# First loads of an eight-core diffusion block: small columns and the unit matrix on ScalarE's queue, weights straight behind the input on SyncE's, four dummy products

## The diff under test

Six small loads leave SyncE's queue and are issued at the head of ScalarE's program: the columns of b_k, b_q and b_v, the unit matrix, and the two halves of c. SyncE issues the input of lane 0, w_q, w_k and the first third of wmod one behind the other. The dummy products are four, not five. The counts that the semaphores wait for stay the same.

```diff
-    WARM = 5
+    WARM = 4
...
             load_x(0)
             wmod_v = wmod.rearrange("(c p) n -> p c n", p=P)
-            sp.dma_start(ident[:], ident_in).then_inc(qk_loaded, 16)
-            sp.dma_start(bqkv_col[:, 0], col(b_q)).then_inc(qk_loaded, 16)
-            sp.dma_start(wk_more[:, :, D], col(b_k)).then_inc(qk_loaded, 16)
             for m, w in enumerate((w_q, w_k, w_v, w_out)):
                 sp.dma_start(wk_more[:, :, 0:D] if m == 1 else attn_st[:, m], w.rearrange("(c p) d -> p c d", p=P)).then_inc(qk_loaded if m < 2 else vo_loaded, 16)
                 if m == 1:
-                    for c in range(C):
-                        sp.dma_start(c_T[:, c], c_in[:, chunk(c)].rearrange("b p -> p b")).then_inc(mod_in_loaded, 16)
                     sp.dma_start(wmod_st[:, :, 0:2 * D], wmod_v[:, :, 0:2 * D]).then_inc(mod_in_loaded, 16)
-                    sp.dma_start(bqkv_col[:, 2], col(b_v)).then_inc(vo_loaded, 16)
...
         @block.scalar
         def _(act):
 
+            def column(dst, b, loaded):
+                act.dma_start(dst, b.rearrange("(c p) -> p c", p=P)).then_inc(loaded, 16)
+
+            column(wk_more[:, :, D], b_k, qk_loaded)
+            act.dma_start(ident[:], ident_in).then_inc(qk_loaded, 16)
+            for c in range(C):
+                act.dma_start(c_T[:, c], c_in[:, chunk(c)].rearrange("b p -> p b")).then_inc(mod_in_loaded, 16)
+            column(bqkv_col[:, 0], b_q, qk_loaded)
+            column(bqkv_col[:, 2], b_v, vo_loaded)
             act.wait_ge(mod_in_loaded, MOD_IN)
             act.activation(silu_c, c_T, ACT.Silu).then_inc(silu_ready, 1)
```

## The program it belongs to

```python
def reference(x, w_q, b_q, ..., c, wmod):          # x (16, 512, 256), c (16, 256), wmod (256, 6*256)
    mod = (_silu(c) @ wmod).reshape(16, 6, 1, -1)
    sa, ca, ga, sb, cb, gb = (mod[:, j] for j in range(6))
    ...                                            # gates ga, gb kept away from zero
    h = _layernorm(x, axis=-1) * (1 + ca) + sa
    q = einsum('bsd,ed->bse', h, w_q) + b_q        # likewise k and v
    attn = softmax(einsum('bqd,bkd->bqk', q, k) / 16, axis=-1)
    x = x + ga * (einsum('bsd,ed->bse', attn @ v, w_out) + b_out)
    h = _layernorm(x, axis=-1) * (1 + cb) + sb
    x = x + gb * ffn(h)    # two layers: windowed attention of 8 heads, then a gated MLP of 682
    return x
```

## Where the time went without the edit

| | |
|---|---|
| time before, median of 3 runs | 422.46 us (419.45 to 431.55) |
| the profiled execution's own time | 422.1 us |
| its span on the slowest core (core 0) | 420.3 us |
| spans of cores 1 to 7 | 415.2, 413.8, 415.5, 414.8, 416.3, 414.9, 418.5 us |
| mean granted TensorE clock, cores 0 to 7 | 0.972, 0.992, 0.986, 0.982, 0.984, 0.978, 0.988, 0.984 |
| TensorE matmul busy | 393.0 us, 93% of the span |
| VectorE, ScalarE, GpSimd busy | 71%, 52%, 41% |

### One profiled run, no edit

How to read it: one execution, slowest core, us unless ns; L and a number is a source line. 1 busy time by engine, 2 the same in 40 slices (tenths; PEclk the granted TensorE clock), 3 DMA queues, 4 the chain that set the end, 5 groups by cost and what they waited for, 6 DMA issues and landing times.

```text
span 420.3 us, 7004 instructions; the slowest of 8 cores (413.8 to 420.3 us)
## 1 busy us (share of the span) xinstructions
PE 393.0 (93%) x2424; PEld 304.7 (73%) x2424; DVE 299.1 (71%) x893; ACT 219.5 (52%) x543; POOL 170.8 (41%) x188
## 2 busy tenths in 40 slices
PE   8899999898789999999999899999999998998896
PEld 3866875676458877776888677768886775787794
DVE  3314977979998689758949878698589767834543
ACT  1144413443898246469962644798347376833320
POOL 1000558765103999403505768033159600000490
PEclk9579999999789999999999999999999998999999
DMA  6854311000100030000042000006000000000011
GB/s 174 294 121 100 122 63 50 1 2 5 48 0 8 15 130 29 0 1 2 2 142 64 5 2 0 0 2 170 18 9 2 1 0 2 2 12 9 6 51 50
DMA packets 22195, 17.96 MB, mean 43 GB/s; under 512 B 9932, under 2 KB 20112, under 8 KB 22160
## 3 DMA queue, kind: packets, MB, share of 16 engines
q1 hardware_dynamic: 22160, 17.52, 13.9%
HBM read 14.37 MB, written 2.10 MB: 39 GB/s over the span
## 4 chain that ended last, share of the span: by engine, by line
PE 56%; DVE 20%; POOL 6%; DMA 5%; ACT 5%; issue 4%; SPq 1%; DVEq 0%; POOLq 0%; ACTq 0%
PE bank L976 10%; PE bank L998 9%; PE bank L868 5%; PE bank L852 5%; PE bank L884 4%; PE bank L935 4%; PE bank L805 4%; DMA half_shift<-f 4%; DVE share_b L1442 2%; PE bank L717 2%; POOL rn L1724 2%; DVE share_b L1421 2%; DVE ss L1404 2%; ACT share_a L1119 2%; DVE share_b L1419 2%
## 5 line engine op out<-in xcount | busy, mean ns | idle before, releaser
L805 PE MATMUL bank<-wqkv_sb,hTq 128*128 128x512 f32 x288 | 72.8, 401 | 1.5 <-DVE share_b L1421 1.0
L976 PE MATMUL bank<-hTf,w_sb 128*128 128x512 f32 (+1 forms) x330 | 66.7, 353 | 3.4 <-DVE hTf L1395 1.5
L1119 ACT ACTIVATE share_a<-share_a,lowest 128x256 f32<-128x256 f32 (+1 forms) x128 | 60.4, 476 | 11.6 <-DVE lowest L1454 11.4
L805 PEld LDWEIGHTS bank<-wqkv_sb,hTq 128*128 128x128 f32 x288 | 52.7, 188 | 15.7 <-DVE share_b L1421 3.1
L976 PEld LDWEIGHTS bank<-hTf,w_sb 128*128 128x128 f32 x330 | 52.5, 189 | 14.3 <-DVE hTf L1395 3.1
L1454 DVE CUSTOM_DVE_ANT_0 share_a<-bank,mask 128x256 f32<-128x256 f32 (+1 forms) x128 | 44.2, 384 | 12.9 <-PE bank L852 12.4
L1724 POOL TENSOR_TENSOR rn<-ss,minus_half 128x16 f32<-128x16 f32 x16 | 46.9, 2930 | 1.3
L1467 DVE TENSOR_SCALAR share_a<-share_a,rs 128x256 f32<-128x256 f32 (+1 forms) x128 | 42.0, 370 | 2.3
L868 PE MATMUL bank<-ident,share_a 128*128 128x128 f32 x224 | 37.2, 289 | 5.6 <-ACT share_b L1129 3.3
L868 PEld LDWEIGHTS bank<-ident,share_a 128*128 128x128 f32 x224 | 25.4, 144 | 19.1 <-issue 11.2
L1609 POOL TENSOR_TENSOR rstd<-mv,eps_t 128x2 f32<-128x2 f32 (+1 forms) x12 | 2.4, 196 | 90.4 <-DVEq L1552 67.3
(11 more groups left out here) (180 smaller groups left out, 753.0 us busy)
## 6 DMA issues: line engine op xcount, KB each, us to landing
w_st<-in_L_ffn_wqkv_dram SPq DMA_DIRECT2D x2, 1536.0 KB, 11.1
w_st<-in_L_ffn_w_dram SPq DMA_DIRECT2D x4, 640.0 KB, 4.0
w_sb<-in_L_ffn_w_dram SPq DMA_DIRECT2D x2, 640.0 KB
x<-in_L_attn_x_dram SPq DMA_DIRECT2D x2, 512.0 KB, 7.3
share_a<-in_L_wmod_dram SPq DMA_DIRECT2D x1, 1024.0 KB, 13.3
x_spill<-x SPq DMA_DIRECT2D x2, 512.0 KB, 3.1
attn_wT<-in_L_ffn_wo_dram SPq DMA_DIRECT2D x2, 512.0 KB, 4.8
w_st<-x_spill SPq DMA_DIRECT2D x2, 512.0 KB, 5.3
```

The costliest lines, as they stand in the source:

```text
L805: last = pe.matmul(ps[j][:], hTq[:, a, c, tile(t)], wqkv_sb[:, b, c, j * INNER:(j + 1) * INNER], start=(n == 0), stop=(n == len(TERMS) - 1))
L976: last = pe.matmul(w1_bank(o, k)[:, 0:width], w1_sb[:, b, q, at:at + P], hTf[:, a, q, tokens], start=(n == 0), stop=(n == len(TERMS) - 1))
L1119: act.activation(keys, keys, ACT.Exp, bias=lowest[:, k:k + 1], scale=-1.0, accum_out=sums[:, k:k + 1]).then_inc(exp_ready, 1)
```

## Forecast, written ahead of the run

TensorE was taken as the bound, with loads binding at the start. The slowest core gains 2 us of gap plus 4 to 5 us of clock, others 1 to 2 us; 5.5 us counted, giving 417.0 us, range 413.0 to 420.5.

## Measured

Slower: a run takes 1.3% more time than it did.

The changed kernel takes 426.2 us (median of 4 runs, 425.6 to 426.93), the kernel before beside it 420.6 us (median of 3 runs, 419.45 to 422.46): a ratio of 1.0128 with a 95% interval of 1.0079 to 1.0178. It is slower.

The account below looks back on a forecast made before the run.

Parts of the forecast that it names:

- TensorE bounds the kernel, and what is lost at its start is kept to the end: Whole kernel: core 0 reaches the value product 7.5 us after core 2, and their spans still differ by 6.5 us.
- A gap on TensorE followed by half clock: Core 0 before the silu: 2.59 us idle, then clock 0.50; gap shrinks to 0 to 0.6 us, clock may stay 1.00.
- ScalarE's six issues: Head of ScalarE's program: the six moved loads' issues take about 3 us and end long before its silu.
- wmod lands 2 to 2.5 us sooner, and the gap ahead of the silu shrinks: Load of wmod's first third: starts about 2.5 us sooner, at 2.3 us; core 0's gap falls to 0 to 0.6 us.
- The weights' product can begin 0.9 to 1.5 us sooner: Product of w_q and w_k, on cores that wait for w_k: 0.9 to 1.5 us sooner, TensorE being free near 7.0 us.
- The dummy product: Ahead of the weights' product: one dummy less frees TensorE near 7.0 us; on the other side, the clock may fall earlier.
- The way to the other side: Ahead of the weights' product: a dummy less and a gap drop the clock, second-queue columns delay weights; 425 us, no own chance.

## Review

### Why the prediction was wrong

Forecast were 417.0 us, with a range of 413.0 to 420.5; measured were 426.2 us, slower than before by 1.3% (0.8 to 1.8%).

**What was right: TensorE bounds the kernel, and what is lost at its start is kept to the end.** The mean start of the value product went from 25.2 to 32.0 us, 6.8 us later, and the mean span from 416.2 to 422.6 us, 6.4 us longer. A gap on TensorE followed by half clock was the right thing to look at; it grew where it was forecast to shrink.

**The step that failed: the small loads were priced by their issue alone.** The prediction gave ScalarE's six issues 3 us, ahead of its silu, and asked no more of them. The issues themselves took 4.5 to 6.0 us and ended at 5.2 to 6.8 us, long before the silu, as was said. But the first product, of w_q and w_k, waits for three of these loads (b_k, the unit matrix, b_q), and the last of them landed far later than before. b_q was there at 5.0 to 5.9 us in the kernel before, where it was issued third on SyncE's queue; as fifth on ScalarE's, beside the large loads, it was there at 12.8 to 14.2 us. That is the main cause: TensorE stood idle for 4.8 to 7.1 us ahead of the weights' product on every core, where it had waited at most 1.5 us before. With b_q counted on a semaphore of its own, which that product does not wait for, the median core span came back from 422.6 to 417.3 us (416.4 before the change), but the time of the slowest core only to 425.5 us, because on some cores w_k was late as well. So for the typical core this wait is shown to be the cause; for the slowest core it is one of two, each of which is enough to keep most of the loss. With b_q issued first on the same queue it was there at 4.7 to 6.3 us, the product began at 9.0 to 11.9 us, and the kernel took 423.6 and 424.6 us (on another chip).

**The sum, on the mean of the eight cores.** The weights' product begins 4.6 us later (13.4 against 8.8 us; w_k itself is there 1.0 us later, the rest is b_q) and takes 3.6 to 3.8 us at half clock instead of 2.0. The wait for the silu behind it, 1.0 us in the mean (at most 2.6 us), is gone, since the silu is done meanwhile. So the modulation products begin 5.2 us later. From there to the value product it takes 15.0 us instead of 13.4, 1.6 us more, as the clock is at half for longer: every core now has such a stretch, five of them without a break to past 26 us, while before two cores had none and none had one past 26 us. 5.2 + 1.6 = 6.8 us.

**"wmod lands 2 to 2.5 us sooner, and the gap ahead of the silu shrinks."** It landed about 1.5 us sooner (9.0 to 10.6 us against 10.5 to 12.1 us). The gap did not profit: the silu then waited for c, which had moved to ScalarE's queue too, and began at 10.6 to 12.6 us against 10.5 to 12.2 us before. Moving the loads up brought hardly any more data: in its first 8 us a core moved 1.20 MB in the mean before (1.13 to 1.30) and 1.23 MB after (1.09 to 1.46).

**"The weights' product can begin 0.9 to 1.5 us sooner."** Even w_k, issued 1.5 us sooner, was there 1 us later than before (9.0 to 10.6 us against 7.7 to 9.6 us), and the input 2.8 us later in the mean (6.8 to 8.9 us against 4.2 to 6.5 us). This limits what the repair of b_q's wait alone gives: with it, three of eight cores waited for w_k until 12.0 to 14.4 us, later than in the change itself, and the kernel took 425.5 us, since its time is that of the slowest core. Why w_k was that late there stays open.

**The dummy product.** It is worth nothing either way: four instead of five in the kernel before gave a ratio of 1.0007 (0.9976 to 1.0037), and five instead of four in the changed one left it at 1.0123, against 1.0128.

**The way to the other side that was named** was 425 us, by an earlier fall of the clock on more cores, a dummy less, and columns on the second queue that delay the weights. The clock did fall earlier, on all eight cores. The dummy was no cause, and the weights were delayed by 1.0 us (w_k) only; what came late were the columns themselves. It was given no chance of its own. That the time stayed within 2%, as was given 0.88, is no merit of the reasoning, as it moved the other way.

That loads on two queues share the same engines is in the Trainium skill, "DMA: Bandwidth & Descriptors", section "Queues, rings and completion order": each of SyncE and ScalarE owns one ring on each of the same 16 DMA engines, and an engine goes round-robin between rings by packets. The traces agree in that the input comes later once small loads run beside it on the other queue: at 6.8 to 8.9 us, 7.9 us in the mean of the cores, against 4.2 to 7.3 us, 5.5 us in the mean, where the same order was issued on SyncE alone. The same section says that a load's signal on an engine lands only after all earlier writes of that engine, on any of its queues, so that a small load can be held by large ones. No run here takes that apart from the round-robin.

What part of the loss each half of the load move has is shown only roughly. The same order on SyncE's queue alone gave 1.0066 (1.0037 to 1.0094), half of the loss, against 1.0128 (1.0079 to 1.0178) with the second queue; the two intervals overlap.

### What to carry to other kernels

Before a load is moved to another queue, write down for each product what its semaphore counts, and price each counted load by its landing and not by its issue: a column of 1 KB that is fifth on a busy second queue can hold the first product longer than the weights do. A wait should count only what its consumer reads, since one late member holds all: here the product of the weights was held by b_q, and with b_q issued first by the unit matrix, and it reads neither. And with eight cores, a repair that mends five of them shows in the median core and not in the time; look at both.

### What the runs showed of the hardware that was not expected

- The same 1 KB load took 3.2 to 4.1 us from issue to landing on SyncE's queue before the weights, 4.0 to 5.6 us as first on ScalarE's queue, and 9.3 to 10.5 us as fifth on it.
- An issue can take several times its usual length: wmod's took 0.47 us before and 1.0 to 2.0 us on five cores after, and c's two took up to 2.51 us instead of 0.98 us. It isn't the second queue alone: with everything on SyncE's queue the unit matrix's took 1.53 us on core 1, and in the kernel before with four dummies c's two took 2.55 us on core 4.
- Little more than half the packets on ScalarE's queue (848 instead of 1504) brought the input 0.7 us sooner in the mean (7.2 against 7.9 us; it was 5.2 us before the change).
- Two queues did not move more data than one: 1.23 MB in the first 8 us with the small loads on ScalarE's queue, 1.38 MB with the same order on SyncE's alone (mean of the eight cores).
- Waits of about 3 us ahead of the weights' product do not tell the clock behind them: after 3.12 us the product took 2.00 us on one core, after 2.77 us it took 3.64 us on another, both with b_q first on ScalarE's queue. With fewer packets on that queue a wait of 2.18 us was followed by 3.69 us. Waits of 4.8 to 7.1 us gave 3.6 to 3.8 us on all eight cores.
- The value product's start is a good gauge of the mean core's end here: 6.8 us later there was 6.4 us longer in the span. For a single core it is rougher: in the changed kernel core 5 reached it at 28.8 us and ended at 421.7 us, core 0 at 30.1 us and 420.0 us.
